# A decoder layer in one program: finer waits at the first projection, earlier query-weight splits, and a new order of the down tiles

**Trace summary.** One profiled execution on the slowest core, in us unless ns is written; L12 is line 12 of the kernel. 1 busy time (PEld: TensorE's weight loads), 2 busy tenths in 40 slices (PEclk: granted clock), 3 DMA queues, 4 the chain that ended last, 5 costly groups with the idle time before them and its releaser, 6 DMA issues.

```text
span 1231.6 us, 17586 instructions
## 1 busy us (share of the span) xinstructions
PE 1184.5 (96%) x6672; PEld 957.8 (78%) x6672; DVE 752.3 (61%) x1268; ACT 497.9 (40%) x854; POOL 414.4 (34%) x382
## 2 busy tenths in 40 slices
PE   5999999999989999999999999999999999999997
PEld 4877777777767888888778888877778887888885
DVE  5766666575686642333562423346799878777774
ACT  4445454455363532222443222236444445444421
POOL 1255665655665010000000100042445742444421
PEclk9999999999999999999999999999999999999999
DMA  8010120200145441000432100023311112511101
GB/s 281 10 27 10 44 61 1 78 35 21 50 133 202 140 151 35 26 26 26 159 115 94 35 26 26 18 77 127 121 52 52 52 52 69 171 52 52 35 18 69
DMA packets 50188, 87.03 MB, mean 71 GB/s; under 512 B 4544, under 2 KB 16832, under 8 KB 50112
## 3 DMA queue, kind: packets, MB, share of 16 engines
q1 hardware_dynamic: 50112, 86.00, 21.4%
HBM read 69.21 MB, written 16.78 MB: 70 GB/s over the span
## 4 chain that ended last, share of the span: by engine, by line
PE 80%; POOL 6%; DVE 5%; ACT 4%; issue 3%; DMA 1%; SPq 0%; POOLq 0%; ACTq 0%; DVEq 0%
PE work L175 14%; PE work L177 13%; PE work L176 13%; PE score L175 5%; PE score L177 5%; PE score L176 5%; PE score L2343 4%; PE score L2345 4%; PE score L2344 4%; PE work L2343 2%; PE work L2345 2%; PE work L2344 2%; PE score L1123 2%; PE work L1668 2%; POOL xs L516 1%
## 5 line engine op out<-in xcount | busy, mean ns | idle before, releaser
L1548 DVE TENSOR_TENSOR pt_l<-work,pt_h 128x512 fp32r<-128x512 f32 x64 | 44.0, 690 | 167.3 <-ACT pt_h L1473 167.3
L1446 POOL TENSOR_TENSOR xr<-xr,bv_row 128x512 f32<-128x512 f32 x16 | 21.6, 1351 | 333.6 <-DMA xr<-x_scratch 333.6
L2020 POOL TENSOR_TENSOR hid<-fg,hid 128x512 fp32r<-128x512 f32 x48 | 81.1, 1708 | 109.6 <-ACT hid L2084 109.6
L497 POOL TENSOR_TENSOR probs<-probs,band 128x544 f32<-128x544 f32 (+1 forms) x64 | 89.9, 1406 | 75.9 <-ACT probs L628 75.6
L1473 ACT CAST pt_h<-work 128x512 fp32r<-128x512 f32 x64 | 37.4, 587 | 173.5 <-PE work L1668 173.5
L175 PE MATMUL score<-ct_h,x_q_h 128*128 128x512 f32 x256 | 103.0, 402 | 1.6 <-DVE ct_l L1542 1.0
L175 PE MATMUL work<-cn,pt_h 128*128 128x512 f32 x256 | 101.8, 397 | 0.0
L177 PE MATMUL score<-ct_h,x_q_l 128*128 128x512 f32 x256 | 100.2, 392 | 0.0
L177 PE MATMUL work<-cn,pt_l 128*128 128x512 f32 x256 | 99.9, 390 | 0.0
L176 PE MATMUL score<-ct_l,x_q_h 128*128 128x512 f32 x256 | 99.8, 390 | 0.0
L176 PE MATMUL work<-cn,pt_h 128*128 128x512 f32 x256 | 99.7, 389 | 0.0
(11 more groups left out here) (235 smaller groups left out, 2995.7 us busy)
## 6 DMA issues: line engine op xcount, KB each, us to landing
x_stage<-in_ctx_t SPq DMA_DIRECT2D x16, 512.0 KB, 4.6
x_stage<-in_ctx_n SPq DMA_DIRECT2D x16, 512.0 KB, 4.5
w_stage<-in_wg_t SPq DMA_DIRECT2D x12, 512.0 KB, 3.7
w_stage<-in_wu_t SPq DMA_DIRECT2D x12, 512.0 KB, 3.7
wd_raw<-in_wd_t SPq DMA_DIRECT2D x12, 512.0 KB, 3.6
x_in<-in_x SPq DMA_DIRECT2D x16, 256.0 KB, 2.8
xs<-in_x SPq DMA_DIRECT2D x4, 1024.0 KB, 5.7
x_scratch<-xs SPq DMA_DIRECT2D x4, 1024.0 KB, 4.3
```

The lines of the kernel that those rows point to most:

```text
L497: PL.tensor_tensor(probs[:, n % 2, :, 0:w], probs[:, n % 2, :, 0:w], band[:, c0:c0 + w].unsqueeze(1).to_broadcast([P, HPG, w]), ALU.mult). ...
L1548: V.tensor_tensor(pt_l[:, 4 * c:4 * c + 4, :], src.rearrange("p (k q) -> p k q", q=P), pt_h[:, 4 * c:4 * c + 4, :].bitcast(F32), ALU.subtr ...
L2020: PL.tensor_tensor(hid[:, q, 1, :], g[:, q, :], hid[:, q, 0, :].bitcast(F32), ALU.subtract).then_inc(hidl_done, 1)
```

**Timings so far.**

| | before |
|---|---|
| time, median of 3 runs | 1232.67 us (1232.09 to 1235.67) |
| the profiled execution's own time | 1233.76 us |
| its span | 1231.6 us |
| TensorE matmul busy | 1184.5 us (96%) |
| VectorE busy | 752.3 us (61%) |
| ScalarE busy | 497.9 us (40%) |
| GpSimd busy | 414.4 us (34%) |
| chain of waits, TensorE's share | 80% |
| mean granted clock of TensorE | 0.992 |

**Task.**

```python
x = x + attn(layernorm(x))            # 16 heads of 32, normalised q and k, dilated window mask
x = x + xattn(layernorm(x), ctx)      # one head of width 512 over 2,048 context rows
x = x + ffn(layernorm(x))             # below

# attn
qkv = x @ qkv_w.T + qkv_b
q, k = q / (norm(q) + 1e-6), k / (norm(k) + 1e-6)      # per head
attn = softmax(where(|i-j| <= 16 and (j-i) % 2 == 0, q @ k.T, -inf))
out = (attn @ v) @ out_w.T + out_b

# ffn: hidden width 1536, integer weights times 1/127
h = silu(x @ wg.T) * (x @ wu.T)
out = h @ wd.T
```

**Change tried.**

- Opening of the attention phase: the first projection waits for each of its four weight pieces (`set_lo`, k + 1) instead of for all four. The splits of the bias columns' weights and of the query weights (`KEYS`, `WQ`) stand earlier on ScalarE and VectorE.
- Units 4 to 7 of a chunk: the output projection (and its residual addition) stands before the turn of the next chunk's tokens.
- Feed-forward, all steps: the down tiles go in the order 4 to 7, 0 to 3.
- Last two steps: down tiles n = 6 and 7 of step 10 are done after the last product of step 11, and their additions after all of its hidden tiles. Step 11 makes the parts of its hidden tiles in the order 1, 2, 0, 3, and puts its split down weights where step 10's gate/up weights were (`w[:, 0]`), so that they needn't wait for step 10's down tiles.

```diff
@@ ring_uses, and alike on ScalarE, VectorE and TensorE @@
             elif n < 8:
                 yield from (("v", s, 1, m) for m in value_parts(s, n))
+                if s:
+                    yield ("o", s - 1, t)
                 if more:
                     yield ("x", s + 1, t)
-                if s:
-                    yield ("o", s - 1, t)
@@ ScalarE, opening @@
             norm1(0, 3)
+            part_hi(KEYS)
+            part_hi(WQ)
             squares(0, 0, 0)
             turned("x", 0, 2, xt_h, x_hi)
             squares(0, 0, 1)
             turned("x", 0, 3, xt_h, x_hi)
-            part_hi(KEYS)
-            part_hi(WQ)
             squares(0, 0, 2)
@@ VectorE, opening @@
             spread1(0, 3)
+            dve.wait_ge(cols_landed, 64)
+            V.tensor_copy(wide[:], ...).then_inc(wide_ready, 1)
+            part_lo(KEYS)
             dve.wait_ge(qkb_landed, 16)
             qk_tile(0, 0, 0)
             turned("x", 0, 2, xt_h, xt_l, x_hi)
+            part_lo(WQ)
             square_sums(0, 0, 0)
             qk_tile(0, 0, 1)
             turned("x", 0, 3, xt_h, xt_l, x_hi)
             square_sums(0, 0, 1)
-            dve.wait_ge(cols_landed, 64)
-            V.tensor_copy(wide[:], ...).then_inc(wide_ready, 1)
-            part_lo(KEYS)
-            part_lo(WQ)
             qk_tile(0, 0, 2)
@@ TensorE, opening @@
                 for k in range(DK):
+                    if (s, p, t) == (0, 0, 0):
+                        pe.wait_ge(set_lo, k + 1)
                     last = three(...)
...
             transposes("x", 0, 1)
-            pe.wait_ge(set_lo, DK)
             project_qk(0, 0, 0)
@@ feed-forward @@
-    def down_order(it):
-        return (4, 5, 6, 7, 0, 1, 2, 3) if it == NIT - 1 else tuple(range(TH))
+    TILES = (4, 5, 6, 7, 0, 1, 2, 3)
+    def hidden_order(it):
+        return (1, 2, 0, 3) if it == NIT - 1 else (0, 1, 2, 3)
+    def wd_part(it, part):
+        if it < NIT - 1:
+            return wd[:, :, part, :]
+        return w[:, 0].rearrange(...)[:, 0:4 * D].rearrange(...)[:, :, part, :]
@@ GpSimd @@
-        pool.wait_ge(hidh_done, 4 * it + q + 1)
+        pool.wait_ge(hidh_done, 4 * it + hidden_order(it).index(q) + 1)
...
-            for q in range(4):
+            for q in hidden_order(it):
                 pool_hidden(pool, it, q)
@@ ScalarE @@
     def act_hidden(act, it, q):
         act.wait_ge(hid_done, 4 * it + q + 1)
         if it:
-            wait_pe(act, "d", it - 1, 3 if q in (0, 3) else TH - 1)
+            wait_pe(act, "d", it - 1, TH - 1 if q in (0, 3) else 3)
...
     def act_down(act, it):
         act.wait_ge(wd_landed, 16 * it + 16)
-        if it:
+        if it == NIT - 1:
+            wait_pe(act, "p", it - 1, 1, 6)
+        elif it:
             wait_pe(act, "d", it - 1, TH - 1)
...
+            if not more:
+                act_down(act, it)
+                for q in hidden_order(it):
+                    act_hidden(act, it, q)
+                break
@@ VectorE @@
             dve_hidden(dve, it, 0)
-            dve_add(dve, it - 1, 6)
+            if more:
+                dve_add(dve, it - 1, 6)
             dve_u3(dve, it, 1)
...
-            dve_add(dve, it - 1, 7)
-            if not more:
+            if more:
+                dve_add(dve, it - 1, 7)
+            else:
                 dve_down(dve, it)
...
+        dve_add(dve, NIT - 2, 6)
+        dve_add(dve, NIT - 2, 7)
         for n in range(TH):
             dve_add(dve, NIT - 1, n)
@@ TensorE @@
     def down(pe, it, n):
-        t = down_order(it)[n]
+        t = TILES[n]
         pe.wait_ge(wd_lo, it + 1)
-        pe.wait_ge(hidl_done, 4 * it + (4 if t < ST else 3))
+        tiles = (0, 3) if t < ST else (2, 1)
+        pe.wait_ge(hidl_done, 4 * it + max(hidden_order(it).index(q) for q in tiles) + 1)
...
             product(pe, it, 1, 2)
-            down(pe, it - 1, 6)
+            if it < NIT - 1:
+                down(pe, it - 1, 6)
             product(pe, it, 1, 3)
...
-            down(pe, it - 1, 7)
+            if it < NIT - 1:
+                down(pe, it - 1, 7)
...
+        down(pe, NIT - 2, 6)
+        down(pe, NIT - 2, 7)
         for n in range(TH):
             down(pe, NIT - 1, n)
```

More of the change, by code:

```diff
@@ L903, in _ @@
             spread1(0, 3)
+            dve.wait_ge(cols_landed, 64)
+            V.tensor_copy(wide[:], cols[:, 1:3, :].unsqueeze(3).to_broadcast([P, 2, DK, P])).then_inc(wide_ready, 1)
+            part_lo(KEYS)
             dve.wait_ge(qkb_landed, 16)
@@ L910, in _ @@
             square_sums(0, 0, 1)
-            dve.wait_ge(cols_landed, 64)
-            V.tensor_copy(wide[:], cols[:, 1:3, :].unsqueeze(3).to_broadcast([P, 2, DK, P])).then_inc(wide_ready, 1)
-            part_lo(KEYS)
-            part_lo(WQ)
             qk_tile(0, 0, 2)
@@ L954, in _ @@
                     elif n < 8:
+                        if s:
+                            residual(s - 1, t)
                         if more:
                             turned("x", s + 1, t, xt_h, xt_l, x_hi)
-                        if s:
-                            residual(s - 1, t)
                     elif n < 12 and more:
@@ L1207, in _ @@
                             project_v(s, 1, m)
+                        if s:
+                            project_out(s - 1, t)
                         if more:
                             transposes("x", s + 1, t)
-                        if s:
-                            project_out(s - 1, t)
                     elif n < 12:
@@ L1783, in ffn_events @@
         yield from down(3)
-        for n in range(3):
+        for n in range(2):
             yield ("p", it, 1, n)
             yield from down(4 + n)
+        yield ("p", it, 1, 2)
+        if it < NIT - 1:
+            yield from down(6)
         yield ("p", it, 1, 3)
         yield from turned(0)
-        yield from down(7)
+        if it < NIT - 1:
+            yield from down(7)
         yield from turned(1)
@@ L1913, in w_parts @@
             slot[:, 6].rearrange("p (k c) -> p k c", c=P)
-    def down_order(it):
-        return (4, 5, 6, 7, 0, 1, 2, 3) if it == NIT - 1 else tuple(range(TH))
+    TILES = (4, 5, 6, 7, 0, 1, 2, 3)
[4 more added lines that the diff above has]
+            return wd[:, :, part, :]
+        return w[:, 0].rearrange("p a h c -> p (a h c)")[:, 0:4 * D].rearrange("p (f h d) -> p f h d", f=2, h=2)[:, :, part, :]
     def load_w(sp, n):
@@ L1963, in sync_rest @@
             if it == HB:
-                for h in range(2):
+                for h in (1, 0):
                     for t in range(ST * h, ST * h + ST):
-                        sp.wait_ge(acc_done, TH * (it - 1) + t + 1)
+                        sp.wait_ge(acc_done, TH * (it - 1) + TILES.index(t) + 1)
                         sp.dma_start(o_v[0][:, t], xs[:, t]).then_inc(stored[h], 16)
@@ L1970, in sync_rest @@
                     load_xs(sp, 1, h)
-        for n, t in enumerate(down_order(NIT - 1)):
+        for n, t in enumerate(TILES):
             sp.wait_ge(acc_done, TH * (NIT - 1) + n + 1)
@@ L2087, in act_down @@
         act.wait_ge(wd_landed, 16 * it + 16)
-        if it:
+        if it == NIT - 1:
+            wait_pe(act, "p", it - 1, 1, 6)
+        elif it:
             wait_pe(act, "d", it - 1, TH - 1)
-        A.copy(wd[:, :, 0, :], wd_raw[:]).then_inc(wd_hi, 1)
+        A.copy(wd_part(it, 0), wd_raw[:]).then_inc(wd_hi, 1)
     def act_lead(act):
@@ L2213, in dve_down @@
         dve.wait_ge(wd_hi, it + 1)
-        V.tensor_tensor(wd[:, :, 1, :], wd_raw[:], wd[:, :, 0, :].bitcast(F32), ALU.subtract).then_inc(wd_lo, 1)
+        V.tensor_tensor(wd_part(it, 1), wd_raw[:], wd_part(it, 0).bitcast(F32), ALU.subtract).then_inc(wd_lo, 1)
     def dve_add(dve, it, n):
@@ L2223, in dve_add @@
         else:
-            dve.wait_ge(acc_done, TH * (it - 1) + t + 1)
+            dve.wait_ge(acc_done, TH * (it - 1) + n + 1)
         V.scalar_tensor_tensor(xs[:, t, :], work[:, 2 + n % 2, :], WSCALE, xs[:, t, :], ALU.mult, ALU.add)\
@@ L2350, in down @@
             return
-        t = down_order(it)[n]
+        t = TILES[n]
         c = slice(P * (t % ST), P * (t % ST) + P)
         pe.wait_ge(wd_lo, it + 1)
-        pe.wait_ge(hidl_done, 4 * it + (4 if t < ST else 3))
+        tiles = (0, 3) if t < ST else (2, 1)
+        pe.wait_ge(hidl_done, 4 * it + max(hidden_order(it).index(q) for q in tiles) + 1)
         if TH * it + n >= 2:
             pe.wait_ge(acc_done, TH * it + n - 1)
-        tiles = (0, 3) if t < ST else (2, 1)
         for f, q in enumerate(tiles):
-            last = three(PE, work[:, 2 + n % 2, :], hid[:, q, 0, c], hid[:, q, 1, c], wd[:, f, 0, :], wd[:, f, 1, :],
-                         f == 0, f == 1)
+            last = three(PE, work[:, 2 + n % 2, :], hid[:, q, 0, c], hid[:, q, 1, c],
+                         wd_part(it, 0)[:, f, :], wd_part(it, 1)[:, f, :], f == 0, f == 1)
         end(("d", it, n), last)
```

**Predicted.** TensorE was taken to bound the kernel, its matmuls filling 96% of the span, so its waits count; 1.7 + 1 + 3.6 + 3.2 + 1 = 10.5 us saved gave 1222.2 us, range 1218 to 1228.

**Outcome.** New time over old: 0.9867, so faster.

| | before | after |
|---|---|---|
| time, median | 1232.59 us (1232.09 to 1235.67, 4 runs) | 1216.44 us (1214.97 to 1219.34, 4 runs) |
| the profiled execution's own time | 1233.76 us | 1214.97 us |
| its span | 1231.6 us | 1212.8 us |
| TensorE matmul busy | 1184.5 us | 1178.3 us |
| mean granted clock | 0.992 | 0.994 |

The ratio is 0.9867 (95% interval 0.9841 to 0.9892), 16.2 us by the medians. The profiled executions lie further apart, 18.8 us, since that of after was the fastest of its four. In a second set of runs the same change gave 1214.21 us (4 runs) against 1232.18 us (7 runs), ratio 0.9858 (0.9841 to 0.9874).

A forecast was written before the change was run, and what follows sets the result against it.

The forecast's parts named there:

- the four places: Where TensorE's waits were to shrink: the opening, units 4 to 7, the down tiles and the end.
- End: Last step: two moved down tiles and earlier hidden tiles restart TensorE 3.2 us earlier, leaving 1.3 us of wait.
- The first term: Pause before the last step's down tiles, 4.5 us: restart 3.2 us earlier, with 1.3 us of wait left.
- The clock term: Matmuls behind the end's pause ran at half clock, 0.63 us each; a shorter pause brings about 1 us back.
- Units 4 to 7: Two waits for normalised tokens, 1.3 us together, are covered by the output projection: 1 us saved.
- Down tiles: Nine waits before a step's first down tile go, since tiles 4 to 7 need only hidden tiles 1 and 2: 3.6 us.
- Opening: Projection starts 1.7 us earlier; 2.7 us query-weight wait goes, about 2.9 us comes before the fourth projection; net gain 1.7 us.
- The way to the other side: Query-weight split delays turned tiles, drops opening clock; down-tile waits move to hidden tile 0: about 1234 us; within 0.3%: 0.10.

**Why the time fell by more than was predicted.**

The outcome: TensorE, busy for 96% of the span, was made to wait less in four places, and 1232.59 us became 1216.44 us. The largest single cause is at the end. There TensorE stood 4.48 us before the last step's down tiles and ran at half clock behind it; two down tiles moved into the pause, the hidden tiles made in the order in which they are needed, and down weights split early cut it to 1.25 us at full clock. In the pair of traces this stretch gave 4.84 of 18.8 us, and a kernel with all but this part took 1224.8 us against 1214.21 us with it (6.5 us of that in the last stretch of the traces). Alone, the output projection ahead of the turn gave 3.7 us, the new tile order 4.1 us, the opening 2.3 us.

The prediction was 1222.2 us, 10.5 us saved. The direction and the four places were right; the sizes were not. Term by term:

- **End: shorter pause, 3.2 us, and 1 us of clock.** The first term was exact, and so was its mechanism: the down tiles start 3.22 us earlier relative to the matmul before them. Of this 2.7 us are the two moved tiles; the rest is that GpSimd begins the first of the two hidden tiles needed 0.83 us after the start of the last product's last matmul, where it was 1.37 us before. As forecast, GpSimd's second hidden tile comes last: TensorE restarts 0.10 us behind it in both kernels. The profile's row names VectorE's addition for the remaining 1.25 us, but the one addition that the first down tile needs had ended 0.6 us earlier. The clock term was too small: in the trace of before, eight starts behind the pause are some 0.20 us further apart than after, 1.6 us.
- **Units 4 to 7: 1 us.** Mis-sized, it was 3.7 us, the largest miss of the sum. Only the waits for normalised tokens (1.3 us together) were counted. The list of waits also held two for the low part of the keys, 1.1 us each, ahead of the very output projections that the change moves. They weren't seen as belonging to it, since they come from the order in which the four work banks are handed out, not from the data of the projection.
- **Down tiles: nine waits of 0.4 us, 3.6 us.** The mechanism was right, the size not. Each was worth 0.65 us (0.79 us from start to start in place of 0.23, and 0.31 for the next), so nine gave 5.9 us. A tenth wait of the same kind, 0.62 us at 871.60 us, which the profile lists under GpSimd and not under "issue", gave 0.9 us more, and one other wait grew and took 0.2 us. Against it stands a loss of 1.96 us that was not in the sum: at the change of block the copy of hidden tile 0 waits for the eighth down tile and holds up the turned tiles behind it on ScalarE. With the turned tile's copy set first the loss was 0.51 us. The net is 4.6 us. The traces show 5.3 us over the feed-forward's products (13.95 - 8.66), but some 0.8 us of it, near 840 us, a kernel with the old tile order gained as well.
- **Opening: 1.7 us.** The first projection started 2.0 us earlier, counted from the first turn (4.04 us behind it instead of 6.06 us). The new wait for the fourth projection was forecast at 2.9 us and was 2.28 us. A second one, 0.83 us ahead of the third projection, was not foreseen, so the new waits together (3.1 us) are 0.4 us longer than the 2.7 us for the query weights that they replace. Alone the part gave 2.3 us by the medians, with an interval of 0.2 to 3.8 us. A single pair of traces can't size it: from the first turn to the first chunk the five traces with the new opening save 1.5 to 4.8 us, and two with the old one save 1.2 and 2.1 us over the trace of before. The means, 3.6 us for the five and 1.1 us for the three with the old one (before itself at 0), differ by 2.5 us, an estimate that agrees with the 2.3 us.
- **The way to the other side**, that hidden tile 0's copy would bring new waits, was a real mechanism with the wrong weight. In ordinary steps TensorE doesn't notice. It costs 1.96 us at the change of block, and in the kernel with the tile order alone it made the pause at the end 5.24 us instead of 4.48 us. That the earlier split of the query weights would delay turned tiles by more than the old wait was also true, by 0.4 us only.

So the step that failed is the adding up: removed waits were taken at the length that the rows print (0.40 us where 0.65 us was won), and only those waits were counted that the moved work's own data explain (1 us where 3.7 us was won). With the measured sizes the sum is 2.3 + 3.7 + 4.6 + 4.8 = 15.4 us, of 16.2 us by the medians. The range's lower end, 1218 us, fell to several misses that happened to point the same way: 2.7 us in units 4 to 7, 1.0 us net in the down tiles (2.3 us too little for the nine waits, less the loss at the change of block), and 0.6 us each in the opening and at the end.

That the moved waits would merely turn up elsewhere is refuted for the output projection and the tile order, which alone made the kernel faster by 3.7 and 4.1 us; for the opening, 2.3 us, it is unlikely, but the interval nearly reaches zero. In their traces each saves less at the end than in the middle (the output projection ahead of the turn 1.0 us less than 5.54 us, the opening 0.3 us less than 4.51 us, the tile order what is named above). The first two are no more than identical stretches drift between executions. The three parts' gains alone, 10.1 us, are more than the 7.4 us of the kernel that has all three and not the end part; with its interval of 5.7 to 10.3 us this may be scatter, and it isn't settled.

**What to carry to other kernels.**

On an engine that is nearly always busy, a wait costs more than its row prints: here 0.65 us for 0.40 us, since the next matmul could have started before the last one ended. Where a row names one engine and the program waits for several, compare each candidate's end with the restart: here the addition that ended last was not one that the restarting matmul waits for. Before reordering work that shares a ring of buffers, write down which earlier user each item now waits for; the wait that goes or comes is often that one. Take independent work that is already due into the longest pause at the end of a phase, and look at the copies whose own waits the reordering lengthened: on an in-order engine everything behind them is late as well.

**What the runs showed that was not expected.**

- The opening alone scatters over 6.3 us in ten runs (1226.84 to 1233.12), the tile order alone over 1.8 us in seven. The ten runs fall into two groups about 4 us apart, and the slower four have the lower granted clock (0.990 to 0.992 against 0.994 to 0.996). Only one of the ten, of the faster group, has a trace, so where the slower ones lose it isn't known.
- A pause of 4.5 or 5.2 us of TensorE near the end was followed by half clock in every trace that has it; one of 1.2 or 1.25 us by none. In the opening, where it paused 2.3 us, some executions show a stretch at half clock behind it (the rows of after have matmuls of 0.63 us at 27.02 us) and others don't: the kernel with the opening alone had a granted clock of 1.00 from 16 to 50 us.
- Half clock does not need a pause. In all eight traces TensorE goes through 40 matmuls of one column each, without a wait that the rows show, and the clock falls at their end. After:

```profile
52.01 3.73 PE L1094 MATMUL work<-cols,wk_raw 128*128 128x1 f32 x32
55.60 1.03 PE L1099 MATMUL work<-cols,wide 128*128 128x1 f32 x8
56.56 0.61 PE L1125 MATMUL score<-qbd_h,kt_h 64*128 64x288 f32 x2
```

  The granted clock was 1.00 until 56 us, 0.64 from 56 to 58 us and 0.51 from 58 to 60 us. In the kernel with the opening alone it was 1.00 from 50 to 55 us and 0.51 from 55 to 60 us, with TensorE busy all the time. How long the half clock lasted behind these matmuls differed between executions, which is one source of the drift in the first 137 us.
